# Both batches' state products side by side, channel decays a unit later, and one-column sums moved to GpSimd in the tail

### What does this kernel compute?

```python
# the chunk scan; the kernel uses chunks of 128 where the reference has 64, which gives the same sum
Yd = einsum('bcln,bcsn,bhcls,bcshp->bclhp', Cc, Bc, Lmat, xc)
decay_states = exp(Acum[..., -1:] - Acum)
states = einsum('bcln,bhcl,bclhp->bchpn', Bc, decay_states, xc)
new = exp(Acum[..., -1])[..., None, None] * carry + states     # chunk by chunk
Yo = einsum('bcln,bchpn,bhcl->bclhp', Cc, prev, exp(Acum))
...
# the feed-forward
rmsnorm(x) = x * rsqrt(mean(x * x) + 1e-5)
bitlinear(x, w, b) = act_quant(rmsnorm(x)) @ weight_quant(w).T + b
h = gelu(bitlinear(x, w1, b1))
y = bitlinear(h, w2, b2)
out = layernorm(x + y)                                         # (v - mean) / sqrt(var + 1e-5)
```

### What does the change do?

The decayed tokens xde of both batches are kept, in one buffer for even and one for odd chunks, and after the second batch's output TensorE makes both state products in turn, each on its own 32 columns of the array. The exponentials of the channel decays run in units 1 and 3, behind that unit's second value eviction, and their products (channel_scores) in units 2 and 4. In the tail GpSimd computes the mean square with epsilon and the variance with epsilon itself, ahead of its power; VectorE's two instructions for them are gone. One semaphore of the second layer norm is shared with the first.

```diff
@@ -105,7 +105,7 @@
         c_q = m.put("c_q", [P, NCH // 2, CH], F32)
         g_m = m.put("g_m", [P, 2, 4, CH], F32)
         xdt = m.put("xdt", [P, 2, NH, HD], F32)
-        xde = m.put("xde", [P, 2, NH, HD], F32)
+        xde_even = m.put("xde_even", [P, 2, NH, HD], F32)
         state = m.put("state", [P, DI], F32)
         d_all = m.put("d_all", [P, 2, NH], F32)
 
...
@@ -128,6 +128,7 @@
         w_rows = m.put("w_rows", [P, 9, D], F32)
         w_t = m.put("w_t", [P, 2, DK, P], F32)
         keep = m.put("keep", [80, T], F32)
+        xde_odd = SbufMap(nc, v_at + 13 * V_TILE, v_at + 14 * V_TILE).put("xde_odd", [P, 2, NH, HD], F32)
         m = SbufMap(nc, v_at + 14 * V_TILE, v_at + 16 * V_TILE)
         dt_raw = m.put("dt_raw", [80, T], F32)
         dt_neg = m.put("dt_neg", [80, T], F32)
...
@@ -242,7 +243,7 @@
             sem(n) for n in ("shift_done", "xf_done", "xq_done", "xq_pe", "xqt_done", "h_pe", "h_pre", "h_done", "h_sq", "h_abs", "h_mean", "h_r",
                              "h_scale", "h_round", "hq_done", "hq_pe", "hqt_done"))
         y_pe, y3_step, y3_r, y3_done = sem("y_pe"), sem("y3_step"), sem("y3_r"), sem("y3_done")
-        y3_bn, y3_base = sem("y3_bn"), sem("y3_base")
+        y3_bn, y3_base, y3_var = sem("y3_bn"), sem("y3_base"), sem("y3_var")
         y_st = [sem(f"y_st{j}") for j in range(SETS)]
 
         ORDER = [8, 4, 5, 6, 7, 0, 1, 2, 3]
...
@@ -409,7 +410,7 @@
 
             def token_root(b):
                 cols = slice(BT * b, BT * (b + 1))
-                pool.wait_ge(ln2_var, b + 1)
+                pool.wait_ge(ln_var, B + b + 1)
                 pool.tensor_tensor(ln_rstd[:, cols], ln_v[:, cols], half[:, cols], ALU.pow).then_inc(tok_r, 1)
 
             def size_root(b):
...
@@ -419,12 +420,16 @@
 
             def hidden_root(i):
                 j = i % SETS
+                pool.wait_ge(h_sq, i + 1)
+                pool.tensor_scalar(h_ms[:, j:j + 1], h_ss[:, j:j + 1], 1.0 / FF, EPS, ALU.mult, ALU.add).then_inc(h_mean, 1)
                 pool.wait_ge(h_mean, i + 1)
                 pool.tensor_tensor(h_rms[:, j:j + 1], h_ms[:, j:j + 1], half[:, 0:1], ALU.pow).then_inc(h_r, 1)
 
             def tile_root(i):
                 j = i % SETS
-                pool.wait_ge(y3_step, 3 * i + 3)
+                pool.wait_ge(y3_step, 2 * i + 2)
+                pool.tensor_scalar(y_var[:, j:j + 1], y_mv[:, j, 1:2], 1.0, EPS, ALU.mult, ALU.add).then_inc(y3_var, 1)
+                pool.wait_ge(y3_var, i + 1)
                 pool.tensor_tensor(y_rstd[:, j:j + 1], y_var[:, j:j + 1], half[:, 0:1], ALU.pow).then_inc(y3_r, 1)
 
             token_root(0)
...
@@ -554,10 +559,10 @@
                     decays(n)
                 for v in range(4 * n + 1, 4 * n + 4):
                     v_out(v)
-                if n == 0:
-                    channel_decays(0, cd_early, slice(64, 128), 2)
-                if n == 2:
-                    channel_decays(1, cd_late, slice(0, 128), 4)
+                    if v == 4 * n + 1 and n == 1:
+                        channel_decays(0, cd_early, slice(64, 128), 2)
+                    if v == 4 * n + 1 and n == 3:
+                        channel_decays(1, cd_late, slice(0, 128), 4)
 
             def split(g):
                 act.wait_ge(w_ld, 32 * (g + 1))
...
@@ -853,13 +858,14 @@
                                   causal[:].unsqueeze(1).to_broadcast([P, 2, CH]), ALU.mult).then_inc(gm_done, 1)
 
             def decayed_scores(n):
+                c, b = divmod(n, B)
                 e = em[:, n % 2]
                 dve.wait_ge(l_exp, n + 1)
                 if n < UNITS - B:
                     dve.wait_ge(xdt_done, n + 1)
-                    if n >= 2:
-                        dve.wait_ge(s_pe, n - 1)
-                    dve.tensor_tensor(xde[:, n % 2], xdt[:, n % 2], e[:, :, CH - 1].unsqueeze(2).to_broadcast([P, NH, HD]), ALU.mult).then_inc(xde_done, 1)
+                    if n >= 4:
+                        dve.wait_ge(s_pe, n - 3)
+                    dve.tensor_tensor((xde_even, xde_odd)[c % 2][:, b], xdt[:, n % 2], e[:, :, CH - 1].unsqueeze(2).to_broadcast([P, NH, HD]), ALU.mult).then_inc(xde_done, 1)
                     dve.wait_ge(xde_done, n + 1)
                 dve.wait_ge(gm_done, 4)
                 for half in range(2):
...
@@ -909,9 +915,9 @@
                 if n in (2, 4, 6):
                     chunk_state(n // 2 - 1)
                 decayed_scores(n)
-                if n == 1:
+                if n == 2:
                     channel_scores(cd_early, slice(64, 128), 0)
-                if n == 3:
+                if n == 4:
                     channel_scores(cd_late, slice(0, 128), 1)
             gated(UNITS - 1)
 
...
@@ -1061,7 +1067,7 @@
                     dve.wait_ge(ln2_stat, i + 1)
                     dve.bn_aggr(mv[:, i], bn6[:, i]).then_inc(ln2_mean, 1)
                 dve.wait_ge(ln2_mean, BT * (b + 1))
-                dve.tensor_scalar(ln_v[:, cols], mv[:, cols, 1], EPS, None, ALU.add).then_inc(ln2_var, 1)
+                dve.tensor_scalar(ln_v[:, cols], mv[:, cols, 1], EPS, None, ALU.add).then_inc(ln_var, 1)
 
             def token_shifts(b):
                 cols = slice(BT * b, BT * (b + 1))
...
@@ -1183,11 +1189,6 @@
                 dve.wait_ge(h_done, i + 1)
                 dve.tensor_reduce(h_am[:, j:j + 1], hid[:, j], AX.X, ALU.max, apply_absolute_value=True).then_inc(h_abs, 1)
 
-            def mean_square(i):
-                j = i % SETS
-                dve.wait_ge(h_sq, i + 1)
-                dve.tensor_scalar(h_ms[:, j:j + 1], h_ss[:, j:j + 1], 1.0 / FF, EPS, ALU.mult, ALU.add).then_inc(h_mean, 1)
-
             def scale(i):
                 n, j = 4 * i, i % SETS
                 dve.wait_ge(h_r, i + 1)
...
@@ -1212,12 +1213,10 @@
                 dve.wait_ge(y_pe, i + 1)
                 dve.scalar_tensor_tensor(out=y_out[:, j], in0=ps[:, TILE_BANKS[j] + 1, 0:D], scalar=h_deq[:, j:j + 1], in1=x1[:, i],
                                          op0=ALU.mult, op1=ALU.add).then_inc(y3_step, 1)
-                dve.wait_ge(y3_step, 3 * i + 1)
+                dve.wait_ge(y3_step, 2 * i + 1)
                 dve.bn_stats(y_bn[:, j], y_out[:, j]).then_inc(y3_bn, 1)
                 dve.wait_ge(y3_bn, i + 1)
                 dve.bn_aggr(y_mv[:, j], y_bn[:, j]).then_inc(y3_step, 1)
-                dve.wait_ge(y3_step, 3 * i + 2)
-                dve.tensor_scalar(y_var[:, j:j + 1], y_mv[:, j, 1:2], EPS, None, ALU.add).then_inc(y3_step, 1)
 
             def finish(i):
                 j = i % SETS
...
@@ -1440,12 +1431,13 @@
                             mm = pe.matmul(ps[HD * h:HD * (h + 1), 3, t * CH:(t + 1) * CH], state[q, HD * at:HD * (at + 1)], decayed[q, at],
                                            start=False, stop=t == CT - 1)
                 mm.then_inc(y_pe1, 1)
-                if c < NCH - 1:
-                    at = 64 * ((c + 1) % 2) + 32 * b
+                if c < NCH - 1 and b:
                     pe.wait_ge(xde_done, n + 1)
                     if c >= 1:
                         pe.wait_ge(st_done, c)
-                    pe.matmul(ps[at:at + 32, 4], tok[:, NCH * b + c, 0:32], xde[:, n % 2].rearrange("p h d -> p (h d)"), start=True, stop=True).then_inc(s_pe, 1)
+                    for own in range(B):
+                        at = 64 * ((c + 1) % 2) + 32 * own
+                        pe.matmul(ps[at:at + 32, 4], tok[:, NCH * own + c, 0:32], (xde_even, xde_odd)[c % 2][:, own].rearrange("p h d -> p (h d)"), start=True, stop=True).then_inc(s_pe, 1)
 
             values(0)
             pe.wait_ge(bc_ld, 16 * 8)
```

More of the change, by code:

```diff
@@ L235, in decoder_layer @@
         att_hi, att_lo, wo_hi, wo_lo = sem("att_hi"), sem("att_lo"), sem("wo_hi"), sem("wo_lo")
-        ot_pe, ot_done, y2_pe, ln2_step, ln2_stat, ln2_mean, ln2_var, tok_r, x2_done = (
-            sem(n) for n in ("ot_pe", "ot_done", "y2_pe", "ln2_step", "ln2_stat", "ln2_mean", "ln2_var", "tok_r", "x2_done"))
+        ot_pe, ot_done, y2_pe, ln2_step, ln2_stat, ln2_mean, tok_r, x2_done = (
+            sem(n) for n in ("ot_pe", "ot_done", "y2_pe", "ln2_step", "ln2_stat", "ln2_mean", "tok_r", "x2_done"))
         ld_wf0, ld_wf1, ld_fb, wq_abs, wq_step, wq_scaled, wq_clipped, wq_sum, wq_done, wqt_pe, wqt_done, idb_done = (
@@ L1230, in _ @@
             sizes(0)
-            mean_square(0)
             sizes(1)
-            mean_square(1)
             scale(0)
@@ L1244, in _ @@
             token_shifts(1)
-            mean_square(2)
             whole(1)
@@ L1256, in _ @@
             whole(2)
-            mean_square(3)
             finish(1)
@@ L1265, in _ @@
             sizes(4)
-            mean_square(4)
             hidden(5)
@@ L1272, in _ @@
             outputs(3)
-            mean_square(5)
             finish(3)
@@ L1279, in _ @@
             hidden(7)
-            mean_square(6)
             whole(5)
@@ L1283, in _ @@
             sizes(7)
-            mean_square(7)
             finish(4)
@@ L1700, in hidden @@
```

(2 more changed lines are left out.)

### What did one profiled run look like?

The page is one execution under the profiler, slowest core; times in us unless marked ns, Lnnn a source line. Parts: engine busy times, 40 slices in busy tenths (PEclk is TensorE's granted clock), DMA queues, the critical chain, the costliest instruction groups (busy, mean ns, idle before and its releaser), DMA issues.

```text
span 547.1 us, 7648 instructions
## 1 busy us (share of the span) xinstructions
PE 505.2 (92%) x2948; PEld 292.3 (53%) x2951; DVE 452.4 (83%) x599; ACT 355.0 (65%) x444; POOL 58.0 (11%) x63
## 2 busy tenths in 40 slices
PE   6899898999989999999999999999999999996634
PEld 3345676777865555554545455664454554544323
DVE  5696487967577889989898989649899999958986
ACT  1868856665046667575767658346788978748874
POOL 5000033434410000000000000000000100002221
PEclk9999899999999999999999999999999999998697
DMA  6414600002301000000000000222000000000001
GB/s 158 153 19 88 122 19 20 20 2 78 97 20 38 1 21 19 20 1 20 20 2 19 19 20 1 67 72 103 20 2 19 0 1 2 2 0 0 20 20 38
DMA packets 25524, 18.71 MB, mean 34 GB/s; under 512 B 3984, under 2 KB 24384, under 8 KB 25488
## 3 DMA queue, kind: packets, MB, share of 16 engines
q1 hardware_dynamic: 25200, 18.18, 11.9%
q10 hardware_dynamic: 288, 0.05, 0.1%
HBM read 16.58 MB, written 1.25 MB: 33 GB/s over the span
## 4 chain that ended last, share of the span: by engine, by line
PE 76%; DVE 10%; ACT 8%; issue 3%; DMA 1%; POOL 1%; ACTq 0%; POOLq 0%; DVEq 0%
PE ps L1582 20%; PE ps L1570 17%; PE ps L1531 12%; PE ps L1400 8%; PE ps L1616 4%; PE ps L1592 3%; PE ps L1365 2%; PE ps L1431 1%; ACT e_buf L595 1%; PE ps L1473 1%; DVE fs L1184 1%; PE ps L1343 1%; DVE xc L806 1%; DMA w_rows<-in_L_attn_W_in_dram 1%; PE ps L1440 1%
## 5 line engine op out<-in xcount | busy, mean ns | idle before, releaser
L595 ACT ACTIVATE e_buf<-ps,m_bias 128x1024 f32<-128x1024 f32 x128 | 135.7, 1111 | 35.1 <-PE ps L1570 34.9
L1582 PE MATMUL ps<-e_buf,v_all 128*64 128x512 f32 x512 | 117.3, 598 | 0.0
L996 DVE TENSOR_SCALAR e_buf<-e_buf 128x2048 f32<-128x2048 f32 x64 | 78.1, 1220 | 23.3 <-ACT e_buf L595 23.2
L1007 DVE TENSOR_TENSOR e_sum<-e_sum,e_buf 128x2048 f32<-128x2048 f32 x31 | 70.8, 2285 | 0.4
L1582 PEld LDWEIGHTS ps<-e_buf,v_all 128*64 128x64 f32 x512 | 33.9, 136 | 67.0 <-issue 61.8
L1570 PE MATMUL ps<-q_hi,k_hi 64*128 64x512 f32 x256 | 57.5, 445 | 0.9 <-ACT e_buf L595 0.8
L1570 PE MATMUL ps<-q_lo,k_hi 64*128 64x512 f32 x256 | 50.7, 391 | 0.0
L1570 PE MATMUL ps<-q_hi,k_lo 64*128 64x512 f32 x256 | 50.4, 389 | 0.0
L1570 PEld LDWEIGHTS ps<-q_hi,k_hi 64*128 64x128 f32 x256 | 24.0, 183 | 39.5 <-issue 33.6
L1365 PE MATMUL ps<-x_t,w_t 128*128 128x512 f32 x72 | 35.1, 630 | 3.7 <-ACT w_t L457 3.6
L532 ACT ACTIVATE v_all<-ps 128x512 f32<-128x512 f32 x32 | 19.1, 598 | 27.6 <-PE ps L1400 27.6
(11 more groups left out here) (219 smaller groups left out, 949.4 us busy)
## 6 DMA issues: line engine op xcount, KB each, us to landing
ctx_raw<-in_ctx_dram SPq DMA_DIRECT2D x8, 256.0 KB, 5.1
w_raw<-in_L_xattn_Wq_dram SPq DMA_DIRECT2D x16, 128.0 KB, 2.2
w_raw<-in_L_xattn_Wkv_dram SPq DMA_DIRECT2D x16, 128.0 KB, 2.3
wf_raw<-in_L_ffn_w_dram SPq DMA_DIRECT2D x2, 1024.0 KB, 6.3
x_in<-in_x_dram SPq DMA_DIRECT2D x2, 512.0 KB, 4.1
w_rows<-in_L_attn_W_in_dram SPq DMA_DIRECT2D x2, 512.0 KB, 7.2
wv_raw<-in_L_xattn_Wkv_dram SPq DMA_DIRECT2D x1, 1024.0 KB, 9.2
cd_late<-ac_dram SPq DMA_DIRECT2D x4, 256.0 KB, 8.4
```

The source lines that it names most:

```text
L595: act.activation(e_buf[:, u % SLOTS, t], ps[:, 2 * t:2 * t + 2], ACT.Exp, bias=m_bias[:, col:col + 1], scale=AD ** -0.5).then_inc(e_done, 1)
L996: dve.tensor_scalar(e, e, E_LO, E_HI, ALU.max, ALU.min).then_inc(clip_done, 1)
L1007: dve.tensor_tensor(e_sum[:], e_sum[:], e_buf[:, u % SLOTS], ALU.add).then_inc(sum_done, 1)
L1582: mm = pe.matmul(ps[AD * h:AD * (h + 1), 4 + g % 2], v_all[:, JT * b + jt, p * P + AD * h:p * P + AD * (h + 1)], e_buf[:, u % SLOTS, t, h] ...
```

### What were the times without the change?

| | before |
|---|---|
| median of three | 548.01 us (547.27 to 548.41) |
| profiled execution: time, span | 548.81 us, 547.1 us |
| busy PE, DVE, ACT, POOL | 505.2, 452.4, 355.0, 58.0 us |
| mean granted clock of TensorE | 0.978 |

### Faster or slower?

The changed kernel takes 539.26 us, the median of four runs (538.75 to 541.13), against 547.64 us for the kernel before in the same comparison: 8.4 us less. The forecast was 541.8 us, 6.2 us less.

A forecast was written before the change was run, and what follows sets the result against it. The prediction took TensorE to end almost every wait in the scan and VectorE to be busiest in the tail. It summed 548.0 - 5.0 (scan) - 1.2 (tail) = 541.8 us, range 539.3 to 544.6.

The forecast's parts named there:

- 5.0 and 1.2 us: Forecast gains: chunk scan 5.0 us less, tail 1.2 us less; the attention between keeps its order and passes the gain on.
- The two ScalarE exponentials that stopped TensorE: Scan, ends of units 0 and 2: cd_early and cd_late exponentials, moved a unit later, gain 1.8 and 1.5 us, 3.3 us.
- The paired state products: Scan, TensorE: three pairs at 1.0 to 1.3 us replace six single products at about 0.95 us, 2.3 us gained.
- the row that was read for it: Attention's value products: 598 ns each, yet 512 fill only 117.3 us, read as 0.46 us a pair.
- VectorE's fuller unit 4: Scan: unit 4 holds about 11.6 us of VectorE against a TensorE period near 10 us; 0.6 us charged.
- The tail: After the attention: removals on the chain gain 2.0 us, longer roots cost 0.8 us, so 1.2 us less.
- roots that come 0.2 us later: Tail: a root comes about 0.2 us later where nothing hides it; about four on the chain, 0.8 us.
- the 0.3 to 0.5 us of the estimate: Tail, GpSimd: estimated time of each of the sixteen additions it gains.

### Why was the prediction right, and where its terms were off?

The main cause of the measured gain is TensorE's path through the scan. With both scan parts changed and the tail left as it was, the kernel took 541.04 us against 548.61, 6.7 us less by the ratio (5.0 to 8.4). In the traces of two kernels that differ in the scan alone, both with the new tail and neither with a fall of the clock, the stretch from the first score exponential to the first attention weights takes 89.9 and 83.2 us, 6.7 us less. The sums moved to GpSimd in the tail gain the rest: with them alone the kernel took 545.88 us against 547.57, 0.9 to 3.1 us less. The forecast had 5.0 and 1.2 us, 541.8 us in all; 539.26 us was measured. The direction and the three mechanisms held (the stalls of TensorE, the state products side by side, the one-column sums off VectorE), but most terms were too small, and nearly all to the same side. So 539.26 us lies on the lower edge of the range, 0.04 us under the 539.3 that it names.

- **The two ScalarE exponentials that stopped TensorE: 1.8 and 1.5 us forecast, 2.1 and 1.8 us in the traces.** The exponentials of the channel decays stood in front of the read that TensorE waited for. Moved a unit later they cost it nothing. The forecast counted the idle time alone, and rightly (in brackets, in the timeline of the kernel before):

```profile
64.09 0.74 PE L1343 MATMUL ps<-seg_m,seg_w 104*128 104x512 f32 x2 [1.81 <-ACT em L509]
86.30 0.73 PE L1343 MATMUL ps<-seg_m,seg_w 104*128 104x512 f32 x2 [1.54 <-ACT em L509]
```

It left out that the two matmuls behind such a gap also take longer: 0.74 and 0.73 us here, 0.47 us in a running stream. With the channel decays moved alone the kernel took 542.65 us instead of 547.57.

- **The paired state products: 2.3 us forecast, about 2.8 us in the chain.** The forecast let a pair cost 1.0 to 1.3 us. A pair took 0.86 and 0.98 us, the same as a single product before, so the whole of three products (0.85, 0.97 and 0.98 us) is gained. With the pairing alone the ratio was 0.9944, 3.1 us. The price of a pair is the term that was mis-sized, and the row that was read for it was misread: 117.3 us for 512 matmuls was taken as 0.46 us for a pair of products, but the trace counts instructions, and an f32 product here is two of them (one state product is "x2"). A pair of 512-column products on two tiles is therefore 0.92 us, which is the price of one state product; the same row, read rightly, said that the second is free, where the forecast put a pair at up to 0.35 us above a single one (1.3 against 0.95 us). The Trainium skill states, on its page TensorE: Matmul & The Clock Gate, Part 3 (Packing small matmuls), that matmuls whose outputs lie in different column groups run concurrently, three of them 2.38 times as fast as in turn; this case's trace agrees that they overlap, with 0.86 us for two products and for one.

- **VectorE's fuller unit 4: 0.6 us charged, 0.2 us paid.** The second channel product now falls into unit 4, the fifth of the scan, where VectorE also updates the state. It does get full (the chain goes through VectorE from 92.35 to 102.00 us with no wait for another engine), but TensorE has 9.5 us of other work in that time, and only the last 0.2 us are a wait, in the changed kernel as in the one with the decays moved alone.

- **The tail: 1.2 us forecast, 0.9 to 3.1 us measured alone.** The figure fits, but not the whole working: the forecast saw only removals from VectorE and roots that come 0.2 us later. The sums take 0.19 and 0.26 us on GpSimd, not the 0.3 to 0.5 us of the estimate. The root of a variance comes only 0.1 us later (for tile 5 it was done 0.90 us after the variance, 0.81 us with the sum on VectorE). And that of a mean square can come earlier: for tile 6 the 0.14 us sum had stood in VectorE's list for 2.4 us, behind a reduction of 1.21 us and a hidden layer of 1.28 us, and GpSimd with it; now GpSimd starts as soon as ScalarE has summed. In two traces that enter the tail at the same 477.4 us, VectorE was 1.6 us ahead at the scale of tile 6, 0.6 us of it from that step, and 1.1 us were left at the end.

- **The clock, which the forecast left out.** In both traces of the kernel before TensorE's granted clock fell to 0.50 (1.2 GHz) behind the first gap, in which it had been idle for 1.8 us, and six value matmuls took 2.56 us instead of 1.40. Two other kernels with the same gap kept 2.4 GHz. Where it fell the scan took 1.4 us more. By the Trainium skill, page TensorE: Matmul & The Clock Gate, Part 1 (The HAM clock gate), the idle state is the slow one, and the point at which the clock rises differs from run to run. The first agrees with the kernel before, whose clock was 1.00 up to the gap and 0.79 and 0.50 in the 4 us behind it. The second is another thing than what was seen here, that the clock fell in two traces of four; no run shows what decided it. So removing the gap may also remove this loss in some executions, which would account for the 4.9 us of the decays alone against 3.8 us between traces without the fall (89.9 and 86.1). That is argued, not shown: filling the gap with 3.43 us of matmuls kept the clock at 1.00 but cost as much as it could have saved (548.22 against 547.57 us), and the interval of the 4.9 us, 3.2 to 6.6, is wider than the effect.

Measured one at a time the three parts give 4.9, 3.1 and 2.0 us, 10.0 us in all, and together 8.4 us by the medians or 7.6 us by the ratio. Each of the three has an interval of more than 1 us to either side, so the runs don't show whether the parts overlap. The scan stretches of single traces do add up: 3.8 us for the decays and 3.0 us for the pairing, against 6.5 to 6.7 us for both.

What stays open is why the tail of unchanged code varies between 59.4 and 61.6 us from trace to trace. TensorE's mean granted clock in it was 0.82 in the shortest and 0.73 in the longest, but between them the order isn't kept: 0.76 came with 60.1 us and 0.78 with 61.0 us. No single trace can price a change of 1 us there. The timed comparisons can bound it, and two traces that enter the tail at the same time show where it comes from.

### What carries over to other kernels?

Where one engine sets the pace, look for the short work of another engine that sits in front of what it waits for, and move it to where the first engine has something else to do; two ScalarE instructions of 1.9 us cost TensorE 3.9 us here (3.4 us of idle time and 0.5 us of slower matmuls behind it), and nothing after being moved a unit later. Before pricing overlap by a row, check how many instructions one product is in that row. And a one-column sum belongs on the engine that uses it next, if that one is idle: it isn't only its 0.15 us that counts, but also the instructions of 1.2 and 1.3 us that it stands behind.

### What did the runs show of the hardware that was not expected?

An f32 state product of 512 columns with 32 outputs costs TensorE 0.85 to 0.98 us alone, and a pair of them on neighbouring column tiles costs 0.86 to 0.98 us together. The first two matmuls behind an idle gap of 1.5 to 1.8 us took 0.73 us at full clock instead of 0.47. A one-column multiply-and-add took 0.19 and 0.26 us on GpSimd (means of two groups of eight), 0.15 us on VectorE, while the power beside it took 0.54 us in most places and up to 0.92 us. The start of one and the same kernel took 55.0 us in one trace and 52.3 us in another. An idle gap of 1.8 us was followed by a granted clock of 0.50 (1.2 GHz) in two of four traces.
